# Attention operands of a two-layer convolution and mixer kernel: how queries, keys and values reach the layout of the matmuls

**Profile.** One profiled execution on the slowest core, in us unless ns is written; L12 is line 12 of the kernel. 1 busy time (PEld: TensorE's weight loads), 2 busy tenths in 40 slices (PEclk: granted clock), 3 DMA queues, 4 the chain that ended last, 5 costly groups with the idle time before them and its releaser, 6 DMA issues.

```text
span 12127.2 us, 234845 instructions
## 1 busy us (share of the span) xinstructions
PE 10076.8 (83%) x93442; PEld 7659.3 (63%) x93442; DVE 8382.0 (69%) x12233; ACT 7232.8 (60%) x12225; POOL 3142.1 (26%) x1549
## 2 busy tenths in 40 slices
PE   5888888888888888888888888888888888888887
PEld 4666666666666666666666666666666666666666
DVE  5677676676766767767667677676776766767666
ACT  4556665566655666555665556665566655666555
POOL 1222222232222322222222222232222222322223
PEclk9999999999999999999999999999999999999999
DMA  1100111001110011100111100111001110011100
GB/s 37 29 15 15 29 29 29 18 13 29 29 29 21 9 29 29 29 25 5 29 29 29 29 8 22 29 29 29 15 15 29 29 29 16 15 29 29 29 15 15
DMA packets 614470, 287.81 MB, mean 24 GB/s; under 512 B 544656, under 2 KB 547728, under 8 KB 613264
## 3 DMA queue, kind: packets, MB, share of 16 engines
q1 hardware_dynamic: 539536, 136.91, 5.6%
q10 hardware_dynamic: 73728, 134.25, 2.9%
HBM read 136.87 MB, written 134.22 MB: 22 GB/s over the span
## 4 chain that ended last, share of the span: by engine, by line
issue 34%; PE 30%; DVE 16%; ACT 10%; POOL 8%; ACTq 1%; SPq 0%; DVEq 0%; DMA 0%; POOLq 0%
PE large L692 7%; POOL pr L1395 5%; DVE qm L1242 5%; PE large L768 4%; ACT vt L912 3%; PE large L532 3%; DVE bn L1123 2%; PE large L630 2%; PE large L683 2%; PE large L696 2%; ACT pr L967 1%; PE large L553 1%; DVE g L1283 1%; DVE mx L1224 1%; PE large L543 1%
## 5 line engine op out<-in xcount | busy, mean ns | idle before, releaser
L1395 POOL TENSOR_TENSOR pr<-pr 128x1024 bf16<-128x1024 f32 x1024 | 2019.9, 1973 | 6724.1 <-ACT pr L967 6711.3
L692 PE MATMUL large<-qm,ks 128*128 128x256 f32 x8192 | 2733.8, 435 | 87.1 <-issue 87.1
L1242 DVE TENSOR_SCALAR qm<-qs,head 64x512 f32<-64x512 f32 x2048 | 1477.2, 779 | 998.2 <-PE large L696 736.7
L967 ACT ACTIVATE pr<-large 128x1024 f32<-128x1024 f32 x1024 | 1050.4, 1026 | 1503.2 <-PE large L696 1489.7
L692 PEld LDWEIGHTS large<-qm,ks 128*128 128x128 f32 x8192 | 1361.3, 209 | 140.0 <-issue 118.1
L1224 DVE TENSOR_REDUCE mx<-large 128x16 f32<-128x1024 f32 x1024 | 1206.5, 1220 | 311.7 <-PE large L630 297.8
L630 PE MATMUL large<-ks,qm 128*128 128x128 bf16 x8192 | 680.4, 241 | 886.6 <-issue 454.8
L912 ACT ACTIVATE vt<-small 64x128 bf16<-64x128 bf16 x4096 | 1117.1, 273 | 292.1 <-PE small L664 202.7
L696 PEld LDWEIGHTS large<-mt,pick 128*128 128x128 bf16 x8192 | 843.6, 103 | 682.0 <-issue 114.5
L696 PE MATMUL large<-mt,pick 128*128 128x128 bf16 x8192 | 1176.7, 227 | 0.0
L630 PEld LDWEIGHTS large<-ks,qm 128*128 128x128 bf16 x8192 | 571.3, 108 | 941.0 <-issue 845.0
(11 more groups left out here) (137 smaller groups left out, 18938.9 us busy)
## 6 DMA issues: line engine op xcount, KB each, us to landing
gfo<-x SPq DMA_DIRECT2D x512, 256.0 KB, 3.9
out<-planes ACTq DMA_DIRECT2D x512, 256.0 KB, 2.2
qm<-pos_t SPq DMA_DIRECT2D x16, 64.0 KB
ks<-c_eye SPq DMA_DIRECT2D x16, 32.0 KB
xt<-L_conv_W SPq DMA_DIRECT2D x2, 144.0 KB
dft_h<-c_dft_h SPq DMA_DIRECT2D x1, 128.0 KB
inv_h<-c_inv_h SPq DMA_DIRECT2D x1, 128.0 KB
w_p<-proj_t SPq DMA_DIRECT2D x8, 2.0 KB
```

The source lines that it names most:

```text
L692: nc.tensor.matmul(o, ks[:, u % 2, 4 * s + a, :], qm[:, u % 2, 4 * s + a, :], start=True, stop=False)
L967: act(pr[:, s, :, :], slots.get("st", 2 * u + s)[:, :].rearrange("p (a n) -> p a n", a=4), ACT.Exp)\
L1242: last = v.tensor_scalar(qm[0:64, u % 2, :, h * TOK:(h + 1) * TOK], q, head[:, h:h + 1], None, ALU.mult)
L1395: eng.tensor_tensor(w.bitcast(bf16)[:, 0::2], w, w.bitcast(bf16)[:, 1::2], ALU.subtract)\
```

**Old kernel.**

| quantity | value |
| --- | --- |
| time, median of 3 runs | 12118.81 us (12113.82 to 12123.54) |
| span of the profiled execution | 12127.2 us |
| PE busy | 10076.8 us (83%) |
| PE weight loads busy | 7659.3 us (63%) |
| DVE (VectorE) busy | 8382.0 us (69%) |
| ACT (ScalarE) busy | 7232.8 us (60%) |
| POOL (GpSimd) busy | 3142.1 us (26%) |
| DMA packets, bytes | 614470, 287.81 MB |
| L692, scores in float32, PE | 2733.8 us in 8192 instructions |
| L617, values' projection, PE | 523.8 us in 1024 instructions, 512 columns each |
| L585, a float32 matmul of 128 columns with its own weights, PE | 411.5 us in 2048 instructions |
| L897, key copies, 32 x 512, ACT | 699.4 us in 1024 instructions |
| L1233, second part of the values, DVE | 352.3 us in 512 instructions |
| L1395, exponentials split in two, POOL | 2019.9 us in 1024 instructions |

**Task.**

```python
def _local_mixer(x1, w_qkv, b_qkv, pos_emb):      # WIN = 8, HEADS = 4, 8 channels a head
    b, h, w, half = x1.shape
    hb, wb = (h // WIN, w // WIN)
    hc = half // HEADS
    xw = x1.reshape(b, hb, WIN, wb, WIN, half).transpose(0, 1, 3, 2, 4, 5)
    xw = xw.reshape(b * hb * wb, WIN * WIN, half)
    qkv = jnp.einsum('bnc,dc->bnd', xw, w_qkv) + b_qkv
    q, k, v = jnp.split(qkv, 3, axis=-1)
    q, k, v = (heads(q), heads(k), heads(v))
    q = q * hc ** (-0.5)
    sim = jnp.einsum('bhic,bhjc->bhij', q, k) + pos_emb
    attn = jax.nn.softmax(sim, axis=-1)
    out = jnp.einsum('bhij,bhjc->bhic', attn, v)
```

**Modification.** The unit's input is first copied to a window-ordered tile (win) by ScalarE. Queries and keys are projected from it into one PSUM half, keys on partitions 0 to 63 and queries on 64 to 127, head by head, with the two sides of a pair interleaved. The queries are evacuated once, and four transfers put them in their places in qm, whose other places stay zero; the four head-masked VectorE copies are gone. The keys are evacuated by one ScalarE and one VectorE instruction, whose scale is a mask of the side. The values are projected with tokens on partitions, by four matmuls whose stationary operand is a slice of win; ScalarE and VectorE evacuate the two bf16 parts, and four transfers put them in vt, in place of the eight transposes and the eight ScalarE copies. So each unit has eight transfers from SBUF to SBUF, of 32 KB each, all issued by SyncE. The order of work of every engine changes with it: the scores of u + 1 come right behind the first half of the weights of u, the row maxima come first on VectorE, and layer 0's loading stands at two pieces in each of units 0 to 3. The second and part of the first preparation of the next image move from behind the forward transform's first steps into the projection loop.

```diff
@@ -191,19 +181,16 @@
         inv_h = sb("inv_h", [128, 256])
...
         conv_w = sb("conv_w", [128, 9, 128], bf16)
         w_qk = sb("w_qk", [128, 128])
-        w_v = sb("w_v", [128, 128])
+        w_v = sb("w_v", [128, 2 * CA])
         w_p = sb("w_p", [128, 128])
 
...
+        side, b_k = sb("side", [128, 2]), sb("b_k", [64, 2])
         half_pi = sb("half_pi", [128, 1])
...
@@ -227,11 +214,15 @@
 
         y = sb("y", [128, 2, 1024])
         o2 = y[:, 0, 0:PAIRS * 2 * CA]
-        qs = sb("qs", [2 * CA, PAIRS * TOK])
-        vs = sb("vs", [128, 2, PAIRS * TOK], bf16)
-        qm = sb("qm", [128, 2, PAIRS, HEADS * TOK])
-        ks = sb("ks", [128, 2, PAIRS, 2 * TOK])
-        vt = sb("vt", [128, 2, 2, PAIRS, 2, PVW], bf16)
+        win = y[:, 0, PAIRS * 2 * CA:PAIRS * 2 * CA + PAIRS * TOK]
+
+        qs = y[:, 1, 0:PAIRS * TOK].rearrange("p (n t) -> p n t", n=PAIRS)
+        vh = y[:, 1, PAIRS * TOK:2 * PAIRS * TOK].bitcast(bf16).rearrange("p (r a x) -> p r a x", r=2, a=2)
+
+        qm = sb("qm", [128, 2, PAIRS, 2, 128])
+        ks = sb("ks", [128, 2, PAIRS, 128])
+        pick = sb("pick", [128, 4 * PAIRS * TOK], bf16)
+        vt = sb("vt", [128, 2, 2, PAIRS, 2, VW], bf16)
         mx = sb("mx", [128, 2, 4 * PAIRS])
         mt = sb("mt", [128, 2, 128], bf16)
         pr = sb("pr", [128, 2, 4, HEADS * TOK])
...
@@ -445,8 +428,9 @@
                 load(b_p[rows, :], d["L1_conv_proj_b"].rearrange("(c a) -> c a", a=1))
 
                 rows = slice(s * C, s * C + CA)
-                load(w_qk[rows, s * CA:(s + 1) * CA], d["w_qkv_t"][:, 0:CA])
-                load(w_qk[rows, C + s * CA:C + (s + 1) * CA], d["w_qkv_t"][:, CA:2 * CA])
+                for k in range(2):
+                    load(w_qk[rows, k * C:(k + 1) * C].rearrange("p (h s c) -> p h s c", h=HEADS, s=2)[:, :, s, :],
+                         d["w_qkv_t"][:, (1 - k) * CA:(2 - k) * CA].rearrange("p (h c) -> p h c", h=HEADS))
                 load(w_v[rows, s * CA:(s + 1) * CA], d["w_qkv_t"][:, 2 * CA:3 * CA])
 
                 for h in range(HEADS):
...
+            def place_q(u, img):
+
+                r = u % 2
+                eng.wait_ge(act_q.sem, act_q.now(img, u + 1))
+                if u >= 2:
+                    eng.sem_inc(sp_gate, 1)
+                    eng.wait_ge(pe_st.sem, pe_st.now(img, 2 * u - 2))
+                for hp in range(2):
+                    for h in range(2):
+                        row = (2 * hp + h) * 16
+                        eng.dma_start(qm[row:row + 16, r, :, hp, h * TOK:(h + 1) * TOK],
+                                      qs[64 + row:64 + row + 16, :, :]).then_inc(q_in[r].sem, 16)
+
+            def place_v(u, img):
+
+                r = u % 2
+                eng.wait_ge(dve_v.sem, dve_v.now(img, u + 1))
+                if u >= 2:
+                    eng.sem_inc(sp_gate, 1)
+                    eng.wait_ge(pe_pv.sem, pe_pv.now(img, 2 * u - 2))
+                for b in range(2):
                     for s in range(2):
-                        w0 = s * HALF + 8 * j
-                        dst = piece[:, j % 2, :].rearrange("p (w s c) -> p w s c", w=8, s=2)[:, :, s, :]
-                        eng.dma_start(dst, d["x"][n, :, w0:w0 + 8, :]).then_inc(x_in[j % 2].sem, 16)
-
-            image(0)
-            with eng.Fori(0, B - 1) as i:
-                image(i + 1)
+                        eng.dma_start(vt[s * 64:(s + 1) * 64, r, :, :, s, 1:1 + CA]
+                                      .rearrange("p a (t b) c -> p a t b c", b=2)[:, :, :, b, :],
+                                      vh[b * 64:(b + 1) * 64, r, :, :]
+                                      .rearrange("p a (t s c) -> p a t s c", t=4, s=2)[:, :, :, s, :])\
+                           .then_inc(v_in[r].sem, 16)
+
+            def program(i, layer1, layer0, slots):
+                n = i + 1
+                if layer0:
+                    pixels(0, n)
+                    pixels(1, n)
+                if layer1:
+                    for u in range(UNITS):
+                        if u + 2 < UNITS:
+                            place_q(u + 2, i)
+                        if layer0:
+                            for j in INPUT_AT[u]:
+                                if j + 2 < 8:
+                                    pixels(j + 2, n)
+                        if u >= 1 and u + 1 < UNITS and u != MIDDLE + 1:
+                            place_v(u + 1, i)
+                        if u == MIDDLE:
+                            place_v(u + 2, i)
+                else:
+                    for j in range(2, 8):
+                        pixels(j, n)
+                if layer0:
+                    for u in range(2):
+                        place_q(u, n)
+                        place_v(u, n)
+
+            run(eng, program)
 
...
@@ -610,38 +642,31 @@
 
                 def project(u, img, nxt):
 
-                    cols = g2[:, WIN * (u // 2):WIN * (u // 2 + 1), 64 * (u % 2):64 * (u % 2) + 64]
                     eng.wait_ge(*slots.emptied(i, "qkv", u, nxt))
                     p = slots.get("qkv", u, nxt)
-                    nc.tensor.matmul(p[:, 0:512], w_qk[:, :], cols, start=True, stop=True)
-                    nc.tensor.matmul(p[:, 512:1024], w_v[:, :], cols, start=True, stop=True).then_inc(pe_qkv.sem, 1)
+                    eng.wait_ge(act_win.sem, act_win.now(img, u + 1))
+                    nc.tensor.matmul(p[:, 0:512], w_qk[:, :], win, start=True, stop=True)
+                    for t in range(4):
+                        last = nc.tensor.matmul(p[:, 512 + 64 * t:512 + 64 * (t + 1)], win[:, 128 * t:128 * t + 128],
+                                                w_v[:, :], start=True, stop=True)
+                    last.then_inc(pe_qkv.sem, 1)
 
                 def scores(u, img, nxt):
 
-                    eng.wait_ge(act_k.sem, act_k.now(img, u + 1))
-                    eng.wait_ge(dve_qm.sem, dve_qm.now(img, u + 1))
+                    for wait in placed((q_in[u % 2],), img, u):
+                        eng.wait_ge(*wait)
+                    eng.wait_ge(dve_k.sem, dve_k.now(img, u + 1))
                     for s in range(2):
                         eng.wait_ge(*slots.emptied(i, "sm", 2 * u + s, nxt))
                         p = slots.get("sm", 2 * u + s, nxt)
                         for a in range(4):
                             for hp in range(2):
-                                q_hi = qm[:, u % 2, 4 * s + a, hp * 128:(hp + 1) * 128].bitcast(bf16)[:, 1::2]
+                                q_hi = qm[:, u % 2, 4 * s + a, hp, :].bitcast(bf16)[:, 1::2]
                                 k_hi = ks[:, u % 2, 4 * s + a, :].bitcast(bf16)[:, 1::2]
                                 last = nc.tensor.matmul(p[:, (2 * a + hp) * 128:(2 * a + hp + 1) * 128], q_hi, k_hi,
                                                         start=True, stop=True)
                         last.then_inc(pe_sm.sem, 1)
 
-                def values(u, img, nxt):
-
-                    eng.wait_ge(*slots.emptied(i, "vt", u, nxt))
-                    p = slots.get("vt", u, nxt)[:, :].bitcast(bf16)
-                    eng.wait_ge(dve_v.sem, dve_v.now(img, u + 1))
-                    for part in range(2):
-                        for t in range(4):
-                            last = nc.tensor.transpose(p[:, (4 * part + t) * 128:(4 * part + t + 1) * 128],
-                                                       vs[:, part, t * 128:(t + 1) * 128], ident_b)
-                    last.then_inc(pe_vt.sem, 1)
-
                 def maxima(u, img, nxt):
                     eng.wait_ge(*slots.emptied(i, "mt", u, nxt))
                     p = slots.get("mt", u, nxt)
@@ -653,15 +678,17 @@
 
                     eng.wait_ge(*slots.emptied(i, "pv", 2 * u + s))
                     p = slots.get("pv", 2 * u + s)
-                    eng.wait_ge(act_vt.sem, act_vt.now(i, u + 1))
+                    for wait in placed((v_in[u % 2],), i, u):
+                        eng.wait_ge(*wait)
                     eng.wait_ge(pool_rest.sem, pool_rest.now(i, 2 * u + s + 1))
                     for a in range(4):
                         for hp in range(2):
-                            o = p[:, (2 * a + hp) * PVW:(2 * a + hp + 1) * PVW]
+                            o = p[:, (2 * a + hp) * PVS + hp:][:, 0:PVW]
                             words = pr[:, s, a, hp * 128:(hp + 1) * 128].bitcast(bf16)
                             for part in (1, 0):
                                 for vpart in range(2):
-                                    last = nc.tensor.matmul(o, words[:, part::2], vt[:, u % 2, vpart, 4 * s + a, hp, :],
+                                    last = nc.tensor.matmul(o, words[:, part::2],
+                                                            vt[:, u % 2, vpart, 4 * s + a, :, 17 * hp:17 * hp + 17],
                                                             start=(part, vpart) == (1, 0), stop=(part, vpart) == (0, 1))
```

(176 more changed lines are left out.)

149 lines of the change are left out of this document (73 added, 76 removed).

**Outcome.** Run time went up by 7.7%.

The changed kernel takes 13044.15 us (median of 4 runs, 13026.03 to 13066.61) against 12120.49 us of the kernel before (12113.82 to 12123.54): 1.0765 times, with a 95% interval of 1.075 to 1.0781. It is 924 us slower.

A forecast was written before the change was run, and what follows sets the result against it. It took the units to be bound by a chain between engines, not TensorE's work alone. Waits 880 us, TensorE's work 100 and clock 90, less 150 of new waits, made 920 us less: 11200 us, range 10750 to 11750.

The forecast's parts named there:

- the waits before the scores and before the transpose of the maxima, 1176 us, go: TensorE's waits of 454.8 + 344.3 us before bf16 scores and 376.7 us before the maxima's transpose lose what they stand on.
- three quarters of that, 880 us, come back as time, and new waits take 150 us: In the units, 880 of 1176 us return; 150 us taken back as scores and maxima stand one unit nearer their use.
- VectorE loses 1477 us of query copies against some 350 for the keys, ScalarE 1117 us against somewhat over 350 for the window: VectorE drops 1477 us, adds a key pass of about 350; ScalarE drops 1117 us of value copies, adds a window copy.
- the value projection in four matmuls costs 1.6 us a unit: On TensorE, four float32 matmuls of 0.40 us: 1.6 us a unit against 1.0 before, 300 us more over 512 units.
- 100 forecast: TensorE's own work was to give 100 us of the sum, with 383 us of value transposes removed.
- eight transfers need 5 to 9 us a unit and the queries have slack: Transfers take 5 to 9 us of a unit of about 17 us, beside the engines; queries have about a quarter-unit's slack.
- The strongest way to the other side: Query transfers, issued in order by SyncE, land late; half a microsecond net loss per unit gives 12375 us; slower: chance 0.09.
- the clock gives back 90 us: The clock, which dips behind long waits, was to give 90 us of the saving.

**Why the prediction was wrong.**

**The main cause.** The change was forecast to save 920 us and cost 924 us. The cause is the place of VectorE's spectral work in the new order. In each unit VectorE does a step of the spectral mixer in two halves; with both put ahead of the values, the keys and layer 0's pieces again, and nothing else altered, the changed kernel took 12114.31 us instead of 13044.15 us, 930 us less. GpSimd and ScalarE work in one fixed order. GpSimd's product waits for the late reciprocals, and the split of the exponentials, which was ready to start, waits behind the product; ScalarE's function waits for the product, and the next exponentials wait behind the function. TensorE meets both: where one unit passes into the next it waited 5.04 us before the weighing of the values and 1.02 us more before the projection, and with the halves early 1.99 us before the projection alone. Over the kernel the wait before the weighing fell from 574 to 9 us, and that before the projection from 583 to 515 us. With GpSimd's splits alone put ahead of its product the kernel took 13008.0 us, 36 us less: in the same passage ScalarE's arm is as long, and TensorE waited 6.32 us before the projection. The Trainium skill, "PSUM — Partial Sum Buffer", section "Engine vs sequencer instructions", says that the queues of ScalarE, VectorE and GpSimd are strictly first in, first out. The trace agrees: exponentials ready at 2271.34 us were split from 2281.92 us on, after a product that had itself waited 12.97 us.

**The late half is dear only in the new order.** In the kernel before, the second half put behind the query copies, the values and layer 0's pieces cost 118 us (12238.79 against 12121.18 us). The split was waited for there too (305 us), but the four query copies came earlier, and the scores waited 345 us in place of 880 (all their waits together). The changed kernel has no query copies to bring forward. Whether the new place of the scores adds to the price was not tried apart.

**Step: the waits before the scores and before the transpose of the maxima, 1176 us, go.** It held for what they stood on. The row of 455 us before the scores names nothing that ended the wait; with the query copies brought forward in the kernel before it fell to 20 us, which bears out that it stood on them. In the changed kernel the waits before the scores were 75 us, and the value copies were waited for no more; the maxima's transpose waited 217 us in place of 377, now for the maxima.

**Step: three quarters of that, 880 us, come back as time, and new waits take 150 us.** This is the step that failed. The 150 us were for scores and maxima standing nearer to their use; the sum had no term for VectorE's spectral halves, though the diff moved them in plain sight. The five longest waits of the changed kernel, none of which was among the long ones before, were 574 + 583 + 247 + 217 + 154 = 1775 us, twelve times the 150. With the attention order of before on TensorE, VectorE and ScalarE and the changed operations, the kernel took 11852.78 us, 0.9776 of before (0.976 to 0.9793). So there are three pieces: operations and transfers, with layer 0's pieces and the start of the next image at their new places, -271 us (12124 to 11853); the new place of the scores with what goes with it +262 us (to 12114); the late spectral halves +930 us (to 13044). They are the steps of this one path: each is measured with the others as they then stood, and the 118 us above show that a piece can cost much less beside others.

**Why even the kept order gave 271 us and not 920.** The scores still waited 690 us there, 410 of it for the queries' transfers, where they had waited 880 us before (454.8 + 344.3 + 56.2 + 24.7): the query tile becomes free only after the unit's last weights, and the four transfers of a unit then need 4.0 to 6.0 us from the first issue to the last landing (4.1 in the median), where the four copies had needed 1.6 to 6.7 (1.67 in the median). The keys hold a PSUM buffer that layer 0's transposes want (237 us), and the window copy is waited for (164 us). In the kernel before VectorE itself had waited 737 us for these last weights ahead of the query copies, and a faster way to place the queries leaves that part of the wait.

**Step: VectorE loses 1477 us of query copies against some 350 for the keys, ScalarE 1117 us against somewhat over 350 for the window.** Right in direction and on the low side. Their busy times fell by 1301 and 1164 us; the key pass took 409 us, the window copy 318 us, and ScalarE's own key copies fell from 699 to 396 us as well. The work taken off was not what decided: VectorE was busy for only 54% of the span and its spectral half was still late.

**Step: the value projection in four matmuls costs 1.6 us a unit.** At full clock the trace has 1.00 us a unit for it, and 1.44 us in the mean over slow and fast stretches (737.0 us in 512 units, 523.8 before). The step was on the safe side. With the 383 us of transposes gone, these two come to 170 us less, against 100 forecast. TensorE was still busy for 237 us more in all: the projection of queries and keys, the same 512 columns, rose from 558 to 799 us, as it stands behind the new waits and then runs at the lower clock (2.07 us after one of them, 1.10 us elsewhere). With the order of before TensorE was busy for 113 us less than before.

**Step: eight transfers need 5 to 9 us a unit and the queries have slack.** Held, at its upper end: from the first issue to the last landing the four query transfers of a unit took 4.1 us in the median (up to 5.6) and the values' 5.0 (up to 8.4), with 2.1 and 2.9 us from one's issue to its landing. In the changed kernel the queries were waited for 72 us in all. The strongest way to the other side that the prediction named, late query transfers, was therefore not the one that came; it shows only with the attention order of before, where the queries' transfers are waited for 410 us. The Trainium skill, "DMA: Bandwidth & Descriptors", section "Why small descriptors are slow (HBM only)", says that transfers from SBUF to SBUF don't suffer the penalty of small pieces. The trace fits that in part: 32 KB in pieces of 64 bytes landed in 2.9 us, in pieces of 256 bytes in 2.1 us.

**Step: the clock gives back 90 us.** Wrong in sign: the waits grew, and the mean granted clock fell from 0.942 to 0.900. The sum of the waits alone does not set it: with the attention order of before TensorE was idle for 1892 us at a clock of 0.923, in the kernel before for 2050 us at 0.942. Here are the same three units, 12 to 14 of one image. The window of the kernel before (stretch and its length in us; busy us and count of PE, PEld, DVE, ACT and POOL; granted clock; DMA share; GB/s):

```profile
2294.00:2346.00 52.00, 42.31 (x420) 29.17 (x418) 42.46 (x56) 27.50 (x53) 19.86 (x10) 0.90 0.01 1
```

The window of the changed kernel:

```profile
2462.00:2524.00 62.00, 47.42 (x445) 33.56 (x442) 35.87 (x53) 23.35 (x32) 24.98 (x12) 0.83 0.11 13
```

The window of the changed kernel with the spectral halves early:

```profile
2303.00:2347.00 44.00, 40.19 (x448) 29.02 (x445) 36.46 (x52) 23.64 (x32) 21.13 (x11) 1.00 0.15 19
```

The units took 52, 62 and 44 us. Between the last two TensorE is busy for 7.2 us less with the same work, and idle for 10.8 us less (14.6 against 3.8): of 18 us, two fifths came through the clock. Over the whole kernel, early halves took 661 us of idle time and 290 us of busy time off TensorE. These waits thus cost more than their length.

**The stretch to the next image** was not in the sum at all. It grew by 10.4 us an image, some 330 us in 32 images. With the window copy of the next image's first units placed one step earlier on ScalarE, the changed kernel took 12858.59 us, 186 us less, and TensorE's 154 us of waits for that copy were gone; the rest of that stretch was not taken apart.

**What to carry to other kernels.**

Where a change moves work on an engine that works in order, follow each moved result to who waits for it and to what stands behind that one: a late producer holds everything behind its consumers, also work that has nothing to do with it. When the diff holds new operations and a new order, put a price on each by itself; here the operations, with what stayed beside them, were worth -271 us, the order of the attention +1191 us. The price of a moved piece hangs on its neighbours: the late half cost 930 us in the changed kernel and 118 us in the kernel before. And before a wait is counted as a gain, ask what else would end it: a buffer that comes free late keeps a part of it, here 690 of 880 us before the scores.

**What the runs showed of the hardware.**

TensorE at its two levels: the same pair of float32 score matmuls took 0.65 us at a granted clock of 1.0 and 1.17 us at 0.5. From the timeline of the changed kernel, ahead of a wait of 5.04 us (from 2278.92 to 2283.96 us) and behind it:

```profile
2276.04 0.65 PE L719 MATMUL large<-qm,ks 128*128 128x256 f32 x2
...
2290.79 1.17 PE L719 MATMUL large<-qm,ks 128*128 128x256 f32 x2
```

In the clock's record of every run only these two values stand; 0.83 is their mix. The Trainium skill, "TensorE: Matmul & The Clock Gate", section "What's actually happening", has the same two states, 1.2 and 2.4 GHz, set by how busy the array has been.

VectorE beside GpSimd: in the kernel before, the four query copies of a unit took 1.67 us with GpSimd idle and 5.34 us with GpSimd at work. Read at the trace's single instructions, a copy took 0.38 to 0.48 us alone and 2.1 to 2.6 us with GpSimd at work all through it. From its timeline:

```profile
6225.65 1.67 DVE L1242 TENSOR_SCALAR qm<-qs,head 64x512 f32<-64x512 f32 x4 [1.27 <-PE large L696]
...
6239.49 5.34 DVE L1242 TENSOR_SCALAR qm<-qs,head 64x512 f32<-64x512 f32 x4
6239.66 2.47 POOL L1417 TENSOR_TENSOR planes<-planes 128x1040 f32<-128x1040 f32 x1 [4.57 <-DVE planes L1183]
6242.08 2.08 POOL L1395 TENSOR_TENSOR pr<-pr 128x1024 bf16<-128x1024 f32 x1
```

The two GpSimd instructions overlap the second set of copies for 4.55 us, and it took 3.67 us more. Over all 512 units a set of four took 1.67 us and 0.82 us more for each us of GpSimd beside it; in 312 of them there was none. The Trainium skill, "SBUF — State Buffer", section "SBUF: two separate sides", says that VectorE in a two-port mode, or with two SBUF inputs, and GpSimd share a pair of ports by an exclusive lock held for a whole instruction. The trace fits that in the main, as 0.82 is near one. The 1477 us of query copies thus held some 620 us that came from GpSimd beside them (1477.2 - 512 x 1.67); what their removal was worth by itself in the 271 us was not tried apart.
